# One fetch of 40 rows for two consecutive nodes in place of one of 24 rows for each node

### What is the reference?

```python
t = tokens(x)                                   # [16, 1024, 128], layer-normed
h = (t.reshape(M, 128) @ W_gat).reshape(M, HEADS, EXPERTS)       # 4 heads, 4 experts
e = leaky_relu(a_src[src] + a_dst[dst], 0.2)                     # one row an edge
e_max = segment_max(e, dst)
ee = exp(e - e_max[dst])
alpha = ee / (segment_sum(ee, dst)[dst] + 1e-16)
agg = segment_sum(h[src] * alpha[:, :, None], dst) + b_gat
scores = layernorm(agg).reshape(M, HEADS, EXPERTS).mean(1)
w, which = top_2(scores); w = softmax(w)
out = t + sum_over_experts(gate[expert] * (gelu(t @ W1 + b1) @ W2 + b2))
```

### Which lines change?

The four nodes of a group on a partition are now consecutive, since node and token layouts go from (tile, partition) to (partition, tile); so two consecutive nodes have their edges side by side in the list, and one indirect DMA brings 40 rows for both (`SHARED = 2`). A group takes two such DMAs. Scores and products are formed for both nodes on all 40 rows, and the rows that aren't a node's own are masked. The running maximum, denominator and sum no longer ride along as a 25th slot but are combined by operations of their own, and the sum of the products is formed by three halving additions and a reduction over five rows.

```diff
-SLOTS = 24
+SLOTS = 40
 NODES = 4
+SHARED = 2
+WINS = NODES // SHARED
+SETS = P // SHARED
-TERMS = SLOTS + 1
+TERMS = NODES * SLOTS * HEADS
...
-        slot_rows = [k[:, at:at + NODES * TERMS * WIDTH].rearrange("p (c k w) -> p c k w", c=NODES, w=WIDTH)
-                     for k, at in ((KA, 0), (KC, 360))]
+        slot_rows = [KC[:, at:at + WINS * SLOTS * WIDTH].rearrange("p (w k f) -> p w k f", w=WINS, f=WIDTH)
+                     for at in (360, 360 + WINS * SLOTS * WIDTH)]
+        prod = KA[:, 0:NODES * SLOTS * HE].rearrange("p (i m f) -> p i m f", i=SHARED, f=HE)
...
-        x1_chunks = x1_dram.rearrange("(s t p) c -> s p t c", t=TPC, p=P)
-        out_chunks = out.rearrange("b h w c -> (b h w) c").rearrange("(s t p) c -> s p t c", t=TPC, p=P)
+        x1_chunks = x1_dram.rearrange("(s p t) c -> s p t c", t=TPC, p=P)
+        out_chunks = out.rearrange("b h w c -> (b h w) c").rearrange("(s p t) c -> s p t c", t=TPC, p=P)
... (GpSimd, the group's fetch; the extra loop's is changed in the same way)
-                for t in range(NODES):
-                    at = n * NODES + t
+                for t in range(WINS):
+                    at = n * WINS + t
                     pool.indirect_dma_start(
-                        slot_rows[h][:, t, 0:SLOTS, :].rearrange("p k w -> p (k w)"), None, listed,
+                        slot_rows[h][:, t, :, :].rearrange("p k f -> p (k f)"), None, listed,
                         bass.IndirectOffsetOnAxis(ap=slot_idx[:, at:at + 1], axis=0)).then_inc(slots_gathered[h], 16)
... (PE, expert outputs, and the turning of the starts)
-                        last = pe.transpose(Z[:, t % 2, x_ * C:(x_ + 1) * C], HH[:, 2 * x_, t * P:(t + 1) * P], ident[:, :])
+                        last = pe.transpose(Z[:, t % 2, x_ * C:(x_ + 1) * C], HH[:, 2 * x_, t::TPC], ident[:, :])
...
-            pe.transpose(TA[0][:, 0:P], starts[:, 0, 0:P], ident[:, :])
-            pe.transpose(TA[0][:, P:2 * P], degree[:, 0, :], ident[:, :])
-            pe.transpose(TA[1][:, 0:P], degree[:, 1, :], ident[:, :]).then_inc(S["starts_turned"], 1)
+            for into, by_node in ((TA[0][:, 0:P], starts[:, 0, 0:P]), (TA[0][:, P:2 * P], degree[:, 0, :]),
+                                  (TA[1][:, 0:P], degree[:, 1, :])):
+                for a in range(TPC):
+                    for j in range(TPC):
+                        last = pe.matmul(into[QUAD * a:QUAD * (a + 1), QUAD * j:QUAD * (j + 1)], by_node[:, j::TPC],
+                                         ident[:, a::TPC], start=True, stop=True, skip_group_check=True)
+            last.then_inc(S["starts_turned"], 1)
... (ScalarE; node_dram and adst_dram are read with j = TPC consecutive nodes a partition as well)
-                act.activation(exp_out, e_buf, ACT.Exp).then_inc(S["e_exp"], 1)
+                for into, args in exp_parts:
+                    last = act.activation(into, args, ACT.Exp)
+                last.then_inc(S["e_exp"], 1)
... (VectorE)
+            def mark_unused(ends, then):
+                then(tt(past_end[:, 1:, :].rearrange("p i (w k) -> p i w k", k=SLOTS),
+                        bc(bc(slot_iota[:, :], 1, [P, WINS, SLOTS]), 1, [P, SHARED, WINS, SLOTS]),
+                        bc(ends.rearrange("p (w i) -> p i w", i=SHARED), 3, [P, SHARED, WINS, SLOTS]), ALU.is_ge))
+                return tt(unused, past_end[:, 1:, :], past_end[:, 0:SHARED, :], ALU.is_equal)
+            def scores(rows, cols, then):
+                e = work[:, 0:TERMS]
+                heads = terms.rearrange("p i m g -> p (i m) g")
+                best, best_of = by_node(run_max[:, cols, :]), by_set(top_now)
+                for i in range(SHARED):
+                    last = tt(terms[:, i, :, :].rearrange("p (w k) g -> p w k g", k=SLOTS), rows[:, :, :, 0:HEADS],
+                              bc(by_node(a_dst[:, cols, :])[:, i, :, :], 2, [P, WINS, SLOTS, HEADS]), ALU.add)
+                then(last)
                 then(stt(e, e, 0.2, e, ALU.mult, ALU.max))
-                then(stt(e, bc(unused, 3, by_slot), NEG, e, ALU.mult, ALU.add))
-                then(red(run_max[:, cols, :], terms.rearrange("p c k g -> p c g k"), AX.X, ALU.max))
-                return tt(terms, terms, bc(run_max[:, cols, :], 2, [P, NODES, TERMS, HEADS]), ALU.subtract)
+                then(stt(heads, bc(unused.rearrange("p i m -> p (i m)"), 2, [P, SHARED * ROWS, HEADS]), NEG, heads,
+                         ALU.mult, ALU.add))
+                then(red(top_now, every(terms).rearrange("p c k g -> p c g k"), AX.X, ALU.max))
+                then(tt(best_of, best_of, best, ALU.max))
+                then(tt(by_node(kept_args), best, best_of, ALU.subtract))
+                then(tt(best, best_of, best_of, ALU.max))
+                return tt(every(terms), every(terms), bc(top_now, 2, [P, NODES, SLOTS, HEADS]), ALU.subtract)
...
-                then(tt(split(rows[:, :, :, HEADS:]), split(rows[:, :, :, HEADS:]),
-                        bc(exps.rearrange("p c k g -> p (c k) g"), 3, [P, NODES * TERMS, HEADS, EXPERTS]), ALU.mult))
-                then(tt(so_far, so_far, denom[:, cols, :], ALU.mult))
-                red(denom[:, cols, :], exps.rearrange("p c k g -> p c g k"), AX.X, ALU.add)
-                return red(agg[:, cols, :], rows[:, :, :, HEADS:].rearrange("p c k f -> p c f k"), AX.X, ALU.add)
+                for i in range(SHARED):
+                    last = tt(prod[:, i, :, :].rearrange("p m (g x) -> p m g x", g=HEADS), parts,
+                              bc(exps[i], 3, [P, ROWS, HEADS, EXPERTS]), ALU.mult)
+                held = agg[:, cols, :].rearrange("p c (g x) -> p c g x", g=HEADS)
+                then(last)
+                then(tt(held, held, bc(kept, 3, [P, NODES, HEADS, EXPERTS]), ALU.mult))
+                then(tt(denom[:, cols, :], denom[:, cols, :], kept, ALU.mult))
+                each = prod.rearrange("p i (w k) f -> p (i w) (k f)", k=SLOTS)
+                n = SLOTS
+                while n % 2 == 0:
+                    n //= 2
+                    then(tt(each[:, :, 0:n * HE], each[:, :, 0:n * HE], each[:, :, n * HE:2 * n * HE], ALU.add))
+                then(red(sum_now, each[:, :, 0:n * HE].rearrange("p c (k f) -> p c f k", f=HE), AX.X, ALU.add))
+                for i in range(SHARED):
+                    last = red(by_set(den_now)[:, i, :, :], exps[i].rearrange("p (w k) g -> p w g k", k=SLOTS),
+                               AX.X, ALU.add)
+                then(last)
+                then(tt(by_node(denom[:, cols, :]), by_node(denom[:, cols, :]), by_set(den_now), ALU.add))
+                return tt(by_node(agg[:, cols, :]), by_node(agg[:, cols, :]), by_set(sum_now), ALU.add)
```

More of the change, by code:

```diff
@@ L202, in program @@
         tmp_a, tmp_b, tmp_c = (node4(KC, at) for at in (360, 872, 2760))
-        slot_rows = [k[:, at:at + NODES * TERMS * WIDTH].rearrange("p (c k w) -> p c k w", c=NODES, w=WIDTH)
-                     for k, at in ((KA, 0), (KC, 360))]
+        slot_rows = [KC[:, at:at + WINS * SLOTS * WIDTH].rearrange("p (w k f) -> p w k f", w=WINS, f=WIDTH)
+                     for at in (360, 360 + WINS * SLOTS * WIDTH)]
+        prod = KA[:, 0:NODES * SLOTS * HE].rearrange("p (i m f) -> p i m f", i=SHARED, f=HE)
         tail_x = [XG[:, k * CHUNK:(k + 1) * CHUNK].rearrange("p (t c) -> p t c", c=C) for k in range(RING)]
         ye_in = [XT[:, k * TPC * CHUNK:(k + 1) * TPC * CHUNK] for k in range(RING)]
[L208 to L212, removed]
+        work = KB[:, LROW:]
+        e_buf = work[:, 0:TERMS + NODES * HEADS]
+        terms = work[:, 0:TERMS].rearrange("p (i m g) -> p i m g", i=SHARED, g=HEADS)
+        kept_args = work[:, TERMS:TERMS + NODES * HEADS].rearrange("p (c g) -> p c g", g=HEADS)
+        top_now, den_now = (work[:, 656 + 16 * i:672 + 16 * i].rearrange("p (c g) -> p c g", g=HEADS) for i in range(2))
+        sum_now = work[:, 688:688 + NODES * HE].rearrange("p (c f) -> p c f", f=HE)
+        past_end = work[:, 752:752 + (SHARED + 1) * WINS * SLOTS].rearrange("p (i m) -> p i m", i=SHARED + 1)
+        g4 = [work[:, 992 + WIDE * i:992 + WIDE * (i + 1)] for i in range(3)]
+        den_g, score_g, weight_g, gate_g = (work[:, 1040 + 4 * WIDE * i:1040 + 4 * WIDE * (i + 1)].rearrange(
             "p (c x) -> p c x", c=WIDE) for i in range(4))
-        agg_g, sq_g, greater, equal = (work[:, 800 + HE * WIDE * i:800 + HE * WIDE * (i + 1)].rearrange(
+        agg_g, sq_g, greater, equal = (work[:, 1296 + HE * WIDE * i:1296 + HE * WIDE * (i + 1)].rearrange(
             "p (c f) -> p c f", c=WIDE) for i in range(4))
@@ L272, in program @@
         starts_t, ends_t, degree_t = (sb(n, [P, P]) for n in ("starts_t", "ends_t", "degree_t"))
-        starts_x = sb("starts_x", [P, P])
+        starts_x = sb("starts_x", [P, SETS])
         parity = sb("parity", [P, 3])
@@ L280, in program @@
         rest_steps_f, rest_steps_i = sb("rest_steps_f", [1, 2]), sb("rest_steps_i", [1, 2], I32)
-        slot_idx = sb("slot_idx", [P, P], I32)
```

(106 more changed lines are left out.)

### What did one profiled run look like?

The page is one execution under the profiler, slowest core; times in us unless marked ns, Lnnn a source line. Parts: engine busy times, 40 slices in busy tenths (PEclk is TensorE's granted clock), DMA queues, the critical chain, the costliest instruction groups (busy, mean ns, idle before and its releaser), DMA issues.

```text
span 2265.9 us, 16451 instructions
## 1 busy us (share of the span) xinstructions
PE 1093.4 (48%) x4821; PEld 484.9 (21%) x4821; DVE 1595.7 (70%) x3100; ACT 763.0 (34%) x1260; POOL 1212.2 (53%) x1233
## 2 busy tenths in 40 slices
PE   3786878788678888003310532333333332323330
PEld 1222333333543333001100211111111111111110
DVE  5999999996759999996665335455463637382748
ACT  4664845525445555001200321222222222222221
POOL 2000000000057777777776777777777777777771
PEclk8998878788579999555755766666666666666665
DMA  8202031021464222112260252533534353534344
GB/s 293 125 1 57 19 8 38 1 8 38 45 74 88 73 72 70 34 13 43 75 44 10 67 159 67 152 94 69 159 85 147 81 159 69 159 85 145 83 111 106
DMA packets 185735, 182.76 MB, mean 81 GB/s; under 512 B 81580, under 2 KB 164462, under 8 KB 176046
## 3 DMA queue, kind: packets, MB, share of 16 engines
q1 hardware_dynamic: 99262, 88.84, 14.5%
q0 software_dynamic: 43936, 47.85, 12.8%
q10 hardware_dynamic: 42448, 45.04, 6.5%
HBM read 105.23 MB, written 76.40 MB: 80 GB/s over the span
## 4 chain that ended last, share of the span: by engine, by line
POOL 51%; DVE 24%; issue 17%; DMA 3%; PE 3%; SPq 1%; ACT 1%; POOLq 0%; DVEq 0%; ACTq 0%
POOL KC L522 44%; DVE KC L1207 3%; DVE KC L1206 3%; DVE KA L1206 3%; DVE KA L1207 3%; POOL KA L621 3%; POOL KC L621 3%; POOL XG L569 1%; PE hidden_out L690 1%; DVE bn L1112 1%; DVE bn L1070 1%; DMA ARENA_D<-in_x_dram 1%; PE MB L674 1%; SPq L422 1%; DVE mean_var L1077 1%
## 5 line engine op out<-in xcount | busy, mean ns | idle before, releaser
L522 POOL DMA_INDIRECT KC<-node_dram,KB x1026 | 1015.3, 990 | 940.3 <-DMA node_dram<-node_out 627.7
L745 PE MATMUL hidden_out<-XT,W 128*128 128x512 f32 x512 | 299.6, 693 | 555.0 <-ACT ARENA_A L961 554.1
L1654 DVE TENSOR_SCALAR KB<-MB 128x16 f32<-128x16 f32 (+1 forms) x33 | 5.7, 173 | 396.8 <-DMA KC<-payload,slot_idx 221.5
L750 PE MATMUL hidden_out<-ARENA_A,W 128*128 128x512 f32 x512 | 261.9, 636 | 24.9 <-ACT ARENA_A L961 24.9
L961 ACT ACTIVATE ARENA_A<-hidden_out,b1c 128x512 f32<-128x512 f32 x256 | 174.1, 687 | 248.2 <-PE hidden_out L745 247.6
L745 PEld LDWEIGHTS hidden_out<-XT,W 128*128 128x128 f32 x512 | 99.8, 216 | 708.3 <-ACT ARENA_A L961 587.4
L1031 ACT ACTIVATE TA<-KB 128x400 f32<-128x400 f32 x32 | 16.2, 507 | 494.8 <-DVE KB L1661 494.8
L1805 DVE SCALAR_TENSOR_TENSOR XG<-XT,KB,XG 128x128 f32<-128x128 f32 x512 | 144.3, 347 | 17.9 <-DMA XT<-ye_dram 14.2
L964 ACT ACTIVATE ARENA_A<-hidden_out,b2c 128x512 f32<-128x512 f32 x128 | 87.9, 687 | 182.7 <-PE hidden_out L750 182.7
L757 PE MATMUL Z<-ident,ARENA_A 128*128 128x128 f32 x512 | 81.9, 311 | 119.8 <-ACT ARENA_D L972 94.8
L750 PEld LDWEIGHTS hidden_out<-ARENA_A,W 128*128 128x128 f32 x512 | 97.6, 205 | 182.1 <-ACT ARENA_A L961 103.3
(11 more groups left out here) (403 smaller groups left out, 2151.4 us busy)
## 6 DMA issues: line engine op xcount, KB each, us to landing
ye_dram<-ARENA_D ACTq DMA_DIRECT2D x32, 1024.0 KB, 4.1
XT<-ye_dram SPq DMA_DIRECT2D x32, 1024.0 KB, 13.0
KC<-node_dram,KB POOLq DMA_INDIRECT x1026
payload<-XT SPq DMA_DIRECT2D x1, 11520.0 KB
payload<-KC SPq DMA_DIRECT2D x115, 90.0 KB, 1.7
XG<-x_dram SPq DMA_DIRECT2D x32, 256.0 KB, 10.6
out_dram<-XG ACTq DMA_DIRECT2D x32, 256.0 KB, 3.3
KA<-in_L_ffn_edge_index_dram SPq DMA_DIRECT2D x1, 2048.0 KB, 9.2
```

The costliest lines, as they stand in the source:

```text
L522: pool.indirect_dma_start(row_buf[h][:, t, :], None, node_dram, bass.IndirectOffsetOnAxis(ap=KB[:, col:col + 1].bitcast(I32), axis=0)).the ...
L745: last = pe.matmul(PF[i % 2][:, :], W1[:, m // 2, (m % 2) * P:(m % 2) * P + P], XT[:, n * CHUNK:(n + 1) * CHUNK], start=True, stop=True)
L750: last = pe.matmul(PF[i % 2][:, :], W2[:, 2 * m + kk, :], HH[:, 2 * m + kk, :], start=kk == 0, stop=kk == 1)
```

### How long did it take before?

| | |
|---|---|
| time, median of 3 (lowest to highest) | 2271.03 us (2270.01 to 2272.15) |
| profiled execution: its own time, its span | 2267.8 us, 2265.9 us |
| POOL (GpSimd) busy | 1212.2 us, 53% |
| DVE (VectorE) busy | 1595.7 us, 70% |
| PE (TensorE) busy | 1093.4 us, 48% |
| ACT (ScalarE) busy | 763.0 us, 34% |
| chain that ended last, by engine | POOL 51%, DVE 24%, issue 17%, DMA 3%, PE 3% |

### What happened to the run time?

Change in run time: -1.6%.

The changed kernel takes 2235.28 us (median of 4; 2234.86 to 2235.95), against 2270.52 us of the kernel before on the same chip: ratio 0.9844, 95% interval [0.9832, 0.9856]. The 2270.52 us are the three runs told above and one more. It is 35 us faster; the forecast was 66 us faster, 2205 us in a range of 2190 to 2226.

A forecast was written before the change was run, and what follows sets the result against it. The prediction took GpSimd's indirect DMAs, 1.25 us each, to bound the node-group stage. From 2271 us it took 77 us for 62 fewer DMAs and added 11 us for the last two groups: 2205 us, range 2190 to 2226.

The forecast's parts named there:

- GpSimd is the limit, at 1.25 us a DMA: Node-group stage: indirect DMAs follow without real wait, about 0.95 us plus 0.3 us issue each, whether 80 or 1920 bytes.
- 62 DMAs less bring the last gather 77 us forward: Group fetches halve from 128 to 64; 60 ahead of the last gather plus two in the extra loop save 77 us.
- VectorE has slack, 177 us busy in about 224 for eight groups: Node-group stage: VectorE's 129 us per eight groups grows by 8 x 6 to 177 us, within about 224 us.
- Groups 30 and 31 run in series at the end and give back 2 x 5.5 us: Behind the last expert load, nothing hides these groups' attentions, each 5.5 us longer: 11 us given back.
- The strongest way to the other side: Node groups: VectorE becomes the limit at 32 us a group against 30.5, about 2325 us; slower by over 0.2%: chance 0.05.

### Why the prediction missed

The forecast of 2205 us (2190 to 2226) was too low by 30 us. The cause is a term that the sum didn't have: the three additions that replace most of a long reduction read both inputs from SBUF (one of the two on-chip memories that it reads), and an indirect DMA of GpSimd, the engine that sets the pace, is held back when it starts in one of them. With the additions taken out of the changed kernel, and one reduction in their place, it took 2208.4 us, 27 us less; put into the kernel before, on data that nobody uses, they made it 38 us slower, and the same additions with one input in PSUM (the other one) made it only 5 us slower.

- GpSimd is the limit, at 1.25 us a DMA, whatever the DMA brings: the engine and the size held. A fetch of 3200 bytes a partition has the same median as one of 1920, 0.946 us of GpSimd, and GpSimd waits for nothing but its issue in the changed kernel too.
- 62 DMAs less bring the last gather 77 us forward. This is the step that failed. The price of one DMA held as long as VectorE did the old work: with half of the group fetches left out of the kernel before it was 74.6 us faster. But in the changed kernel the last gather came only 44.7 us earlier. The sum took 1.25 us as a constant of the engine, while the mean of a gather rose from 953 to 997 ns; with the group fetches that is about 28 us over 668 DMAs. Of these, 21.6 us lie beside the three additions; most of the rest lies beside an operation on the scores with both inputs in SBUF, which grew from 384 to 640 elements (6.9 us for 0.7). Another 3.9 us were lost ahead of the groups: the first group's fetch started at 1280.1 us instead of 1278.7, although two DMAs fewer (2.5 us) lay ahead of it. The same additions stand in the extra loop there, and without them it started 2.8 us earlier.
- VectorE has slack, 177 us busy in about 224 for eight groups: right for VectorE's own time, 166 us in 231.5; with the additions taken out, the eight groups did take 224.7 us. What was not asked is what VectorE's operations do to the engine beside it while they fill that slack.
- Groups 30 and 31 run in series at the end and give back 2 x 5.5 us: right. From the combination of one to that of the next it takes 22.0 us for 16.5, so 10.9 us for the two. The load of the expert outputs ahead of them took 15.1 us for 13.1, which gave back 2 us more that the sum didn't have.
- The strongest way to the other side was VectorE as the limit, at 32 us a group: it did not come. From the fetch of the first group to that of the 31st a group took 29.2 us on average, for 30.7 before.

The sign stood in the trace of the kernel before, in the loop ahead of the node groups (timeline; start us, duration us, engine):

```profile
1234.17 2.29 DVE L1710 TENSOR_TENSOR ARENA_Y<-ARENA_Y,KC 128x2048 f32<-128x2048 f32 x1
1235.26 2.02 POOL L522 DMA_INDIRECT KC<-node_dram,KB  x1 [0.30 <-issue]
1236.50 2.29 DVE L1711 TENSOR_TENSOR KB<-KC 128x2048 f32<-128x2048 f32 x1
1237.58 2.02 POOL L522 DMA_INDIRECT KC<-node_dram,KB  x1 [0.30 <-issue]
...
1242.23 0.94 POOL L522 DMA_INDIRECT KC<-node_dram,KB  x1 [0.30 <-issue]
```

The same gather takes 2.02 us beside a product of two SBUF tensors, each ending 0.81 to 0.82 us behind the product that was running when it started (these end at 1236.46 and 1238.79), and 0.94 us beside nothing. In the stage of the groups the kernel before had only short operations of this kind, of 0.56 us at most: its large product reads the exponentials from PSUM and its large sum is a reduction with one input, so the mean there (953 ns) hid what the new additions would do.

The Trainium skill, page "SBUF — State Buffer", section "Who interferes with whom", says that a VectorE instruction with two SBUF inputs contends with a GpSimd instruction that reads SBUF, and that one with at most one SBUF input, outside the two-port modes, does not. By that rule, the runs agree: 2.12 us beside two SBUF inputs, 0.95 us with one of them in PSUM. The same section of the Trainium skill reports a probe in which `tensor_tensor` did not stall a DMA, and infers that this is so because writing the descriptors needs only the write side of the port. For the indirect DMAs here, whose row numbers lie in SBUF, the runs measured otherwise, and the measurement decides.

Not tried: taking an SBUF input from the operation on the scores too (4 to 7 us of longer DMAs). Which access of the indirect DMA it is that waits is not shown.

### What carries over to other kernels?

Where GpSimd issues indirect DMAs on the critical path, price a VectorE operation beside it not by its own time alone but by its inputs: with both in SBUF, a DMA that started within it ended 0.8 us behind it or 0.95 us behind its own start, whichever was later. A slower operation with one SBUF input can then make the faster kernel: the plain reduction, 0.8 us a group longer on VectorE, made the changed kernel 27 us faster. And before a duration is taken as constant, look at its spread over the whole trace and at what ran beside its longest cases.

### What did the runs show of the hardware?

- An indirect DMA on GpSimd took 0.94 to 0.95 us beside reductions and beside operations with one input in PSUM, and up to 2.16 us beside an addition of 1280 float32 elements a partition with both inputs in SBUF (1.49 us). Its end was 0.81 to 0.82 us behind the end of the addition that it met, in all 58 cases of the changed kernel and all 58 of the kernel before with the additions put in.
- It was the addition running at its start that counted: with about 30 ns between two additions, the DMA got through before the second had ended. So the three additions, 2.8 us in all, cost GpSimd 0.7 us a group in the changed kernel, and 1.1 us in the kernel before with the additions put in, where the DMAs met the first one earlier (0.4 us behind its start on average, for 0.75).
- The reduction of VectorE, which steps by 16 elements, took 4.43 us for 2560 elements and 3.17 us for 1600; the three additions and a reduction of the 320 left took 3.6 us for 2560.
